# Turning the inverse softmax sums of a pair of heads with an eight-column operand, and spreading them over partitions by DMA

## The chip, the cores and the metric

The kernel runs on one core of one Trainium2 chip. The metric is the device time of one execution in microseconds (us), and the median of the runs is taken. The kernel is written by hand, engine by engine: TensorE (PE; its weight loads are shown apart as PEld), VectorE (DVE), ScalarE (ACT), GpSimd (POOL) and SyncE (SP), which here issues DMA transfers only. The engines wait for each other by semaphores.

## The reference

Eight sequences of 512 rows and 256 columns go through one layer: a layer norm, then a causal attention with a compressed key and value, a routed mixture of experts with a shared part, and the sum of all of them with the input.

```python
xn = layernorm(x)                                   # x [8, 512, 256]
norm_q, norm_kv = rmsnorm(xn @ W_cq), rmsnorm(xn @ W_ckv)
query, key = [nope | rotated rope parts of both], 16 heads
attn = softmax(causal(query @ key.T * scale))       # [8, 16, 512, 512]
out = (attn @ value) @ W_o                          # value = norm_kv @ W_dv
experts = sum of the 6 best of 32 gated FFNs of xn, weighted
shared = silu(xn @ sg) * (xn @ su) @ sd
return x + out + experts + shared
```

The softmax is divided by its row sums. The change is about how the inverse sums reach the place where they are multiplied in.

## The kernel before

The work runs in four stages: a projection of all sequences (up to about 200 us), `heads_first` (sequences 0 to 3, about 200 to 608 us), the experts on sorted rows (up to about 970 us) and `heads_last` (sequences 4 to 7, up to the end). Each of the two head stages has 4 sequences of 16 heads, and two heads are a pair, so there are 32 pairs in each stage and 64 in all.

A head stage is a software pipeline over heads. Each engine runs a `step(bt, g)` for head g, in an order that is written out by hand, and the parts of one head stand at fixed lags: the scores in step g (four products, one for each tile of 128 query rows; between them other work), `turn` one step later (ten PE transposes of 128x128 of the probabilities), the inverses of a pair's row sums two steps after its first head, `values` three steps after (the product of the turned probabilities with the compressed keys, which serve as values), `latent_norm` four steps after (the multiplication with the inverse sums, on DVE) and `latent_hi` and `latent_lo` five steps after (a split of the result in two parts for the output projection). The output projection, `piece`, stands in four of the eight even steps of a sequence. Tensors that begin with `f_` belong to `heads_first`, those with `l_` to `heads_last`. The two stages have the same code at other lines.

The row sums lie on the partitions of the query rows: for a pair, 128 partitions with 8 numbers each (two heads by four tiles). `latent_norm` wants them along the free axis, and the same number on each of the 64 partitions of a head. Before the change it is done like this. DVE takes the reciprocal of the 128x8 sums (`inverses`, L1303 and L1766). Then `spread_inverses` repeats each number 64 times, 128x512 in all (on POOL in `heads_first`, L1078, and on ACT in `heads_last`, L1688). In the odd step, just ahead of the values, PE turns this with four transposes (`turn_norms`, L1135 and L1573):

```python
for t in range(TT):
    mm = pe.transpose(norms_ps[:, t * P:(t + 1) * P],
                      spread[:, p % 2, t].rearrange("p i n -> p (i n)"), ident[:])
```

ACT copies the 128x512 result out of PSUM (`copy_norms`, L1236 and L1695), and DVE multiplies (`latent_norm`, L1315 and L1778). Other lines that the text speaks of: L1127 and L1565 are the scores, L1149 and L1587 the turn of the probabilities, L1164 and L1602 the values, L1224 and L1676 the exponentials on ACT (four to a head, with a read of the sum behind each), L1230 and L1683 the copy of the turned probabilities on ACT, L63 to L65 the products of the output projection and of the queries, and L1783 `latent_lo`.

SP runs along beside the steps: `during(b)` issues the loads of the next sequence's `nqt` and `nkv` and the store of the finished sequence, each behind a wait.

## Time and profile before

| | |
|---|---|
| median of 3 runs (lowest, highest) | 1384.87 us (1383.31, 1386.27) |
| span of the profiled execution | 1381.9 us |
| own time of the profiled execution | not listed; taken as span plus 3.0, the distance to the median |
| busy time of PE, PEld | 1291.0, 959.9 us |
| busy time of DVE, ACT, POOL | 844.4, 858.4, 617.0 us |

The busy time of an engine is an average over four stages with different limits, so for a change inside the head stages the windows in them count more than the table. Matmuls are pipelined: a row of the timeline that groups several of them ends later than the next group starts, so the cost of a group is read from the start of one to the start of the next.

### The profile page before, as it was taken

The page shows a single profiled execution, that of the slowest core. Times are in us where ns is not written, and L with a number is a line of the kernel's source. Part 1 is how long each engine was busy: PE and PEld are TensorE (multiplying, and loading weights), DVE is VectorE, ACT ScalarE, POOL GpSimd, SP SyncE. Part 2 cuts the span into 40 slices and gives each one's busy share as a digit, 9 for nine tenths or more (in the row PEclk, how much of TensorE's full clock was granted, in tenths as well). Part 3 has the DMA queues.
Part 4 walks back from the last instruction along what each step waited for, and adds up shares of the span by engine and source line. Part 5 has one row for each costly group of instructions (what it writes and reads, how often), then busy time and mean ns, then how long its engine had stood idle before and what let it go on. Part 6 is the DMA issues. An engine that isn't in the chain of part 4 may idle for free. (4 is left out here: it accounts for less than half of the span.)

```text
span 1381.9 us, 24599 instructions
## 1 busy us (share of the span) xinstructions
PE 1291.0 (93%) x7384; PEld 959.9 (69%) x7385; DVE 844.4 (61%) x3207; ACT 858.4 (62%) x2326; POOL 617.0 (45%) x542
## 2 busy tenths in 40 slices
PE   4999769999999999969999999997999999999997
PEld 3666446767777667757788888886667767777765
DVE  4587678777777677723333333333777777777774
ACT  1455427776677577635556656664777777777673
POOL 1111117777775777710000000001888888887820
PEclk9899979999999999999999999998999999999999
DMA  9977653333327422259976666664565665765510
GB/s 342 392 281 275 253 228 114 101 106 111 115 98 256 162 95 92 85 155 316 329 232 188 188 183 190 188 186 126 100 92 87 129 99 90 132 104 89 97 28 31
DMA packets 147284, 223.28 MB, mean 162 GB/s; under 512 B 13846, under 2 KB 128214, under 8 KB 142294
## 3 DMA queue, kind: packets, MB, share of 16 engines
q1 hardware_dynamic: 99350, 157.72, 33.9%
q0 software_dynamic: 36864, 53.50, 18.9%
q10 hardware_dynamic: 10944, 10.49, 2.6%
q8 instruction: 65, 1.06, 0.3%
q14 instruction: 61, 0.50, 0.1%
HBM read 105.27 MB, written 116.39 MB: 160 GB/s over the span
## 5 line engine op out<-in xcount | busy, mean ns | idle before, releaser
L1523 POOL DMA_INDIRECT l_sums<-sorted_y,slot_no x192 | 300.1, 1563 | 424.7 <-DMA l_sums<-base_dram 366.9
L1068 POOL DMA_INDIRECT sorted_x<-f_xn_row,slot_no x192 | 204.7, 1066 | 49.2 <-issue 44.5
L1224 ACT ACTIVATE f_prob<-f_prob,f_negmax 128x512 f32<-128x512 f32 (+3 forms) x256 | 142.6, 557 | 121.3 <-DVE f_negmax L1297 110.8
L2075 DVE SCALAR_TENSOR_TENSOR act_f<-hidden,rows_in,ps 128x96 f32<-128x96 f32 x224 | 70.5, 315 | 231.1 <-ACT hidden L2038 231.0
L1676 ACT ACTIVATE l_prob<-l_prob,l_negmax 128x512 f32<-128x512 f32 (+3 forms) x256 | 141.7, 555 | 104.9 <-DVE l_negmax L1760 97.2
L2000 PE MATMUL ps<-wgu_sb,xt_e 128*128 x896 | 184.2, 328 | 0.5 <-issue 0.4
L1565 PE MATMUL ps<-l_kt,l_qt 128*128 128x512 f32 (+3 forms) x512 | 170.5, 447 | 5.4 <-DVE l_qt L1751 4.8
L1127 PE MATMUL ps<-kt_s,f_qt 128*128 128x512 f32 (+3 forms) x512 | 170.8, 448 | 5.0 <-DVE f_qt L1288 4.4
L1297 DVE CUSTOM_DVE_ANT_0 f_prob<-ps,mask_add 128x512 f32<-128x512 f32 (+3 forms) x256 | 121.0, 486 | 83.5 <-issue 82.5
L1760 DVE CUSTOM_DVE_ANT_0 l_prob<-ps,mask_add 128x512 f32<-128x512 f32 (+3 forms) x256 | 121.0, 486 | 81.0 <-issue 79.7
L2000 PEld LDWEIGHTS ps<-wgu_sb,xt_e 128*128 128x128 f32 x896 | 139.9, 190 | 3.0 <-issue 2.0
L2018 PE MATMUL ps<-wd_sb,at 96*128 x448 | 139.3, 392 | 1.1 <-issue 0.6
L2046 ACT ACTIVATE rows_out<-ps 128x256 f32<-128x256 f32 x224 | 86.0, 384 | 81.4 <-PE ps L2018 81.3
L1127 PEld LDWEIGHTS ps<-kt_s,f_qt 128*128 128x128 f32 x512 | 82.7, 191 | 42.6 <-DVE f_negmax L1297 10.3
L1565 PEld LDWEIGHTS ps<-l_kt,l_qt 128*128 128x128 f32 x512 | 82.7, 191 | 42.5 <-DVE l_negmax L1760 11.9
L2033 ACT ACTIVATE xt_e<-ps 128x256 f32<-128x256 f32 x224 | 84.7, 378 | 19.2 <-PE ps L1989 19.1
L1989 PE MATMUL ps<-ident,rows_in 128*128 128x128 f32 x448 | 86.4, 274 | 7.6 <-DMA rows_in<-sorted_x 4.7
L2038 ACT ACTIVATE hidden<-ps 128x96 f32<-128x96 f32 x224 | 56.3, 251 | 51.4 <-PE ps L2000 51.4
L1989 PEld LDWEIGHTS ps<-ident,rows_in 128*128 128x128 f32 x448 | 62.1, 141 | 33.1 <-DMA rows_in<-sorted_x 8.2
L1587 PE MATMUL ps<-ident,l_prob 128*128 128x128 f32 x640 | 80.4, 273 | 1.6 <-ACT l_prob L1676 1.6
L1149 PE MATMUL ps<-ident,f_prob 128*128 128x128 f32 x640 | 80.4, 273 | 1.4 <-ACT f_prob L1224 1.4
L1149 PEld LDWEIGHTS ps<-ident,f_prob 128*128 128x128 f32 x640 | 73.9, 141 | 8.0 <-ACT f_pt L1230 1.6
(194 smaller groups left out, 2660.6 us busy)
## 6 DMA issues: line engine op xcount, KB each, us to landing
sorted_x<-zeros SPq DMA_DIRECT2D x14, 2304.0 KB, 9.8
rows_in<-sorted_x SPq DMA_DIRECT2D x112, 288.0 KB, 3.1
sorted_y<-rows_out SPq DMA_DIRECT2D x112, 256.0 KB, 2.1
wgu_sb<-in_wgu SPq DMA_DIRECT2D x16, 384.0 KB, 5.2
x_in<-in_x SPq DMA_DIRECT2D x8, 512.0 KB, 10.3
xn_dram<-xn SPq DMA_DIRECT2D x8, 512.0 KB, 4.0
base_dram<-x_in SPq DMA_DIRECT2D x8, 512.0 KB, 2.9
nqt_dram<-nqt_out SPq DMA_DIRECT2D x8, 512.0 KB, 3.9
```

The lines of the kernel that those rows point to most:

```text
L1068: pool.indirect_dma_start(sorted_x, bass.IndirectOffsetOnAxis(ap=slot_no[:, t, k:k + 1], axis=0), xn_row[buf][:], None).then_inc(scattered ...
L1127: mm = pe.matmul(s_ps[k % 2][:, 0:w], qt[g // 2 % 2][g % 2][:, n * P:w], kt_s[:, b, 0:w], start=True, stop=True)
L1149: mm = pe.transpose(pt_ps[:, at:at + P], prob[:, g % 2, qt_no, kt_no * P:(kt_no + 1) * P], ident[:])
L1224: act.activation(prob[:, i, qt, 0:w], prob[:, i, qt, 0:w], ACT.Exp, bias=negmax[:, i, qt:qt + 1], scale=-1.0, accum_out=rowsum[:, g // 2 % ...
L1297: dve.tensor_tensor_reduce(prob[:, i, qt, 0:w], s_ps[k % 2][:, 0:w], mask[:, S - w:S], -1.0, -MASKED, ALU.add, ALU.min, negmax[:, i, qt:qt ...
L1523: pool.indirect_dma_start(sums[n % NSUM][:, t, :], None, sorted_y, bass.IndirectOffsetOnAxis(ap=slot_no[:, TT * GROUPS[n] + t, k:k + 1], a ...
L1565: mm = pe.matmul(s_ps[k % 2][:, 0:w], qt[g // 2 % 2][g % 2][:, n * P:w], kt[b - HB][:, 0:w], start=True, stop=True)
L1676: act.activation(prob[:, i, qt, 0:w], prob[:, i, qt, 0:w], ACT.Exp, bias=negmax[:, i, qt:qt + 1], scale=-1.0, accum_out=rowsum[:, g // 2 % ...
L1760: dve.tensor_tensor_reduce(prob[:, i, qt, 0:w], s_ps[k % 2][:, 0:w], mask[:, S - w:S], -1.0, -MASKED, ALU.add, ALU.min, negmax[:, i, qt:qt ...
L1989: mm = pe.transpose(xt_ps[par][:, kc * P:(kc + 1) * P], rows_in[j // 2 % AHEAD][:, par, kc * P:(kc + 1) * P], ident[:])
L2000: mm = pe.matmul(gu_ps[1 - par], xt[1 - par][:, kc, :], wgu_sb[kc][:, bass.ds(owner, 1), :].rearrange("p a f -> p (a f)"), start=kc == 0, ...
L2018: pe.matmul(y_ps[1 - par], at[1 - par][:], wd_sb[:, bass.ds(owner, 1), :].rearrange("p a h -> p (a h)"), start=True, stop=True)\
```

## The change

The inverses are turned before they are repeated, and the repetition is done by transfers. `rinv` becomes a pair of 128x8 buffers. `turn_norms` is one transpose with the 128x8 operand; its result is 8 rows of 128 in PSUM, in columns behind the turned probabilities. It stands in the even step, behind the turn of the probabilities and ahead of the last scores of the step. `copy_norms` copies these 8x128 numbers to SBUF on ACT, in the even step behind the exponentials of the third tile. SP then runs `spread_norms`: a store of the 8x128 numbers (4 KB) to DRAM, a wait for that store, and two loads that repeat one head's 512 numbers over 64 partitions each (128 KB written by each). `latent_norm` waits for these loads. `norms` has two buffers. `spread_inverses` is gone on both engines, and with it the wait of `queries` on the copy. `inverses` stands ahead of `latent_norm` in `between`.

SP's program becomes a `step` in the same pipeline as the other engines, since `spread_norms` has its place in each even step: the other loads and stores stand at fixed steps, and the stores of weights that `heads_first` keeps for later are spread over the steps of sequence 2 (`keep`).

```diff
@@ heads_first (heads_last has the same edits)
-    rinv = sb("f_rinv", [P, 2, 2, TT])
-    spread = sb("f_spread", [P, 2, TT, 2, KVR])
+    rinv = [sb(f"f_rinv{i}", [P, 2 * TT]) for i in range(2)]
+    norm_row = [sb(f"f_norm_row{i}", [2 * TT, P]) for i in range(2)]
-    norms = room_c.sb("f_norms", [P, S])
+    norms = [room_c.sb("f_norms0", [P, S]), sb("f_norms1", [P, S])]
-    norms_ps = ps[:, 0, :]
+    norms_ps = pt_ps[:, PT_W:PT_W + P]
@@ SP
+            def spread_norms(b, p):
+                n = NP_ * b + p
+                sp.wait_ge(norms_copied, n + 1)
+                if n > 1:
+                    sp.wait_ge(lat_normed, n - 1)
+                sp.dma_start(norm_dram[p % 2].rearrange("i (t n) -> (i t) n", n=P), norm_row[p % 2][:]).then_inc(norms_stored, 16)
+                sp.wait_ge(norms_stored, 16 * (n + 1))
+                for i in range(2):
+                    sp.dma_start(norms[p % 2][i * KVR:(i + 1) * KVR, :],
+                                 norm_dram[p % 2, i:i + 1].to_broadcast([KVR, S])).then_inc(norms_loaded[p % 2], 16)
...
+            def step(bt, g):
+                b, last = bt.now, bt.last
+                if g % 2 == 0 and bt.back(g, 2):
+                    c, h = bt.back(g, 2)
+                    spread_norms(c, h // 2)
...
+                if b == KEEP and g < NH:
+                    keep(g)
...
-            during(0)
-            during(1)
-            for k in range(2):
-                sp.dma_start(wq_dram[k], wq_s[k][:].bitcast(F32)).then_inc(kept, 16)
-                sp.dma_start(wvo_dram[k], wvo_s[k][:].bitcast(F32)).then_inc(kept, 16)
...
+            pipeline(step)(sp)
@@ POOL (in heads_last the same on ACT)
-            def spread_inverses(b, p):
-                pool.wait_ge(rinv_ready, NP_ * b + p + 1)
...
@@ PE
             def turn_norms(b, p):
-                pe.wait_ge(q_abs, min(NH * b + 2 * p + 6, NH * HB))
-                pe.wait_ge(spread_ready, NP_ * b + p + 1)
-                for t in range(TT):
-                    mm = pe.transpose(norms_ps[:, t * P:(t + 1) * P],
-                                      spread[:, p % 2, t].rearrange("p i n -> p (i n)"), ident[:])
-                mm.then_inc(norms_turned, 1)
+                pe.wait_ge(rinv_ready, NP_ * b + p + 1)
+                if NP_ * b + p > 0:
+                    pe.wait_ge(norms_copied, NP_ * b + p)
+                pe.transpose(norms_ps[0:2 * TT, :], rinv[p % 2][:], ident[:]).then_inc(norms_turned, 1)
...
                 if par == 1 and bt.back(g, 3):
                     b, h = bt.back(g, 3)
-                    turn_norms(b, h // 2)
                     values(b, h // 2)
                 if g < NH:
                     scores(bt.now, g, 2)
                 if bt.back(g, 1):
                     turn(*bt.back(g, 1))
+                if par == 0 and bt.back(g, 2):
+                    b, h = bt.back(g, 2)
+                    turn_norms(b, h // 2)
                 if g < NH:
                     scores(bt.now, g, 3)
@@ ACT
             def copy_norms(b, p):
                 act.wait_ge(norms_turned, NP_ * b + p + 1)
-                act.wait_ge(lat_normed, NP_ * b + p)
-                act.activation(norms[:], norms_ps, ACT.Copy).then_inc(norms_copied, 1)
+                if NP_ * b + p > 1:
+                    act.wait_ge(norms_loaded[p % 2], 32 * ((NP_ * b + p) // 2))
+                act.activation(norm_row[p % 2][:], norms_ps[0:2 * TT, :], ACT.Copy).then_inc(norms_copied, 1)
@@ DVE
             def latent_norm(b, p):
...
-                dve.wait_ge(norms_copied, NP_ * b + p + 1)
-                dve.tensor_tensor(lat[:, p % 2, :], o_ps, norms[:], ALU.mult).then_inc(lat_normed, 1)
+                dve.wait_ge(norms_loaded[p % 2], 32 * ((NP_ * b + p) // 2 + 1))
+                dve.tensor_tensor(lat[:, p % 2, :], o_ps, norms[p % 2][:], ALU.mult).then_inc(lat_normed, 1)
```

On PE, in the middle of `heads_first`, one even step and the values of the odd step behind it stand like this before the change (`f_qt_1879` and `f_qt_1880` are the queries of two heads):

```order
L1149 MATMUL ps<-ident,f_prob 128x128 x10
L1127 MATMUL ps<-kt_s,f_qt_1879 128x128
L1127 MATMUL ps<-kt_s,f_qt_1880 128x512
L1127 MATMUL ps<-kt_s,f_qt_1880 128x384
L1135 MATMUL ps<-ident,f_spread 128x128 x4
L1164 MATMUL ps<-f_pt,f_nkv 64x512 x2
```

The same place on PE with the change (the scores are L1143 there, the turn L1163, the values L1178):

```order
L1163 MATMUL ps<-ident,f_prob 128x128 x10
L1151 MATMUL ps<-ident,f_rinv 8x128
L1143 MATMUL ps<-kt_s,f_qt_1879 128x128
L1143 MATMUL ps<-kt_s,f_qt_1880 128x512
L1143 MATMUL ps<-kt_s,f_qt_1880 128x384
L1178 MATMUL ps<-f_pt,f_nkv 64x512 x2
```

The four transposes between scores and values are gone, and one transpose with eight output rows stands three products earlier, between a transpose and a score.

On ACT, the same even step of `heads_first` before the change (the rows with `f_prob` are the exponentials):

```order
L1224 ACTIVATE f_prob,f_rowsum<-f_prob,f_negmax 128x384
L1224 ACTIVATE f_prob,f_rowsum<-f_prob,f_negmax 128x256
L1230 ACTIVATE f_pt<-ps 128x768
L1224 ACTIVATE f_prob,f_rowsum<-f_prob,f_negmax 128x128
L1224 ACTIVATE f_prob,f_rowsum<-f_prob,f_negmax 128x512
L1224 ACTIVATE f_prob,f_rowsum<-f_prob,f_negmax 128x384
L1236 ACTIVATE f_norms<-ps 128x512
```

And with the change:

```order
L1240 ACTIVATE f_prob,f_rowsum<-f_prob,f_negmax 128x384
L1240 ACTIVATE f_prob,f_rowsum<-f_prob,f_negmax 128x256
L1253 ACTIVATE f_norm_row<-ps 8x128
L1246 ACTIVATE f_pt<-ps 128x768
L1240 ACTIVATE f_prob,f_rowsum<-f_prob,f_negmax 128x128
L1240 ACTIVATE f_prob,f_rowsum<-f_prob,f_negmax 128x512
L1240 ACTIVATE f_prob,f_rowsum<-f_prob,f_negmax 128x384
```

The copy of 128x512 behind the exponentials of the odd step is gone, and a copy of 8x128 stands in the even step, ahead of the copy of the turned probabilities.

On SP, the rows of one sequence of `heads_last` before the change are five issues:

```order
L1497 DMA l_nqt<-nqt_dram 128x1024
L1499 DMA l_nkv<-nkv_dram 128x256
L1501 DMA l_nqt<-nqt_dram 128x1024
L1503 DMA l_nkv<-nkv_dram 128x256
L1492 DMA out<-l_res 128x4x256
```

With the change, a part of a sequence of `heads_last` on SP, with the semaphores that each row waits for (`l_norms_20222` and `l_norms_20223` are the two buffers):

```order
L1520 DMA norm_dram<-l_norm_row 8x128 [waits lat_normed,norms_copied]
L1523 DMA l_norms_20222<-norm_dram 64x512 [waits norms_stored]
L1523 DMA l_norms_20222<-norm_dram 64x512
L1541 DMA l_nkv<-nkv_dram 128x256 [waits pv_ready]
L1520 DMA norm_dram<-l_norm_row 8x128 [waits lat_normed,norms_copied]
L1523 DMA l_norms_20223<-norm_dram 64x512 [waits norms_stored]
L1523 DMA l_norms_20223<-norm_dram 64x512
```

Three issues for each pair have come in between, and SP stands still at the second of them until the store has landed; the older loads now wait behind these.

## Rows read from the trace of the kernel before

**Rows 1.** The page, busy us (share of the span) and instructions of each engine.
```profile
PE 1291.0 (93%) x7384; PEld 959.9 (69%) x7385; DVE 844.4 (61%) x3207; ACT 858.4 (62%) x2326; POOL 617.0 (45%) x542
```

**Rows 2.** Windows in both head stages: us; PE, PEld, DVE, ACT, POOL busy; clock; DMA.
```profile
300.00:350.00 50.00, 50.00 (x299) 35.72 (x298) 38.12 (x142) 34.79 (x90) 37.02 (x41) 1.00 0.32 106
1050.00:1100.00 50.00, 49.26 (x296) 35.42 (x295) 37.28 (x138) 37.26 (x92) 41.78 (x28) 1.00 0.60 96
```

**Rows 3.** Timeline of PE in `heads_last`: start us, us, engine, line, operation, count.
```profile
1063.22 0.59 PE L1565 MATMUL ps<-l_kt,l_qt 128*128 128x256 f32 x2
1063.66 1.25 PE L1587 MATMUL ps<-ident,l_prob 128*128 128x128 f32 x10
1064.75 1.89 PE L1565 MATMUL ps<-l_kt,l_qt 128*128 128x128 f32 x6
...
1066.48 0.60 PE L1573 MATMUL ps<-ident,l_spread 128*128 128x128 f32 x4
1067.01 2.37 PE L1602 MATMUL ps<-l_pt,l_nkv 128*64 128x512 f32 x16
1069.31 0.70 PE L1565 MATMUL ps<-l_kt,l_qt 128*128 128x256 f32 x2
1069.85 1.26 PE L1587 MATMUL ps<-ident,l_prob 128*128 128x128 f32 x10
```

**Rows 4.** Timeline of PE's weight loads, same stretch; [idle before <-releaser].
```profile
1063.44 1.23 PEld L1587 LDWEIGHTS ps<-ident,l_prob 128*128 128x128 f32 x10
...
1069.31 0.30 PEld L1565 LDWEIGHTS ps<-l_kt,l_qt 128*128 128x128 f32 x2 [0.17 <-issue]
```

**Rows 5.** Timeline of PE at narrower operands, in the experts and in the projection.
```profile
800.44 0.27 PE L2010 MATMUL ps<-ident,act_f 128*96 128x128 f32 x1
800.55 0.60 PE L2018 MATMUL ps<-wd_sb,at 96*128 x2
...
180.47 0.27 PE L575 MATMUL ps<-ident,owner_f 128*2 128x128 f32 x1 [0.66 <-DVE owner_f L797]
```

**Rows 6.** A group by line on ACT: count | busy us, mean ns | idle before.
```profile
L2038 ACT ACTIVATE hidden<-ps 128x96 f32<-128x96 f32 x224 | 56.3, 251 | 51.4 <-PE ps L2000 51.4
```

**Rows 7.** Timeline of one pair in `heads_first`, on ACT, PE and DVE.
```profile
304.51 0.19 ACT L1224 ACTIVATION_READ_ACCUMULATOR f_prob<-f_prob,f_negmax 128x1 f32 x1
304.72 0.81 ACT L1230 ACTIVATE f_pt<-ps 128x768 f32<-128x768 f32 x1
...
306.34 2.38 PE L1164 MATMUL ps<-f_pt,f_nkv 128*64 128x512 f32 x16
...
312.22 0.69 DVE L1315 TENSOR_TENSOR f_lat<-ps,f_norms 128x512 f32<-128x512 f32 x1
```

**Rows 8.** Timeline of one pair in `heads_last`, on ACT and DVE.
```profile
1076.72 0.19 ACT L1676 ACTIVATION_READ_ACCUMULATOR l_prob<-l_prob,l_negmax 128x1 f32 x1
...
1083.93 0.69 DVE L1778 TENSOR_TENSOR l_lat<-ps,l_norms 128x512 f32<-128x512 f32 x1
```

**Rows 9.** DMA issues: count, KB of each, median us from issue to landing.
```profile
rows_in<-sorted_x SPq DMA_DIRECT2D x112, 288.0 KB, 3.1
sorted_y<-rows_out SPq DMA_DIRECT2D x112, 256.0 KB, 2.1
...
nkv_dram<-nkv_out SPq DMA_DIRECT2D x8, 128.0 KB, 3.7
...
kvs_bc<-in_kvscale SPq DMA_DIRECT2D x1, 32.0 KB, 5.1
```

**Rows 10.** Timeline of the last pair of `heads_last`: turn of the probabilities, product.
```profile
1363.51 1.28 PE L1587 MATMUL ps<-ident,l_prob 128*128 128x128 f32 x10 [1.57 <-ACT l_prob L1676]
...
1368.17 0.69 DVE L1778 TENSOR_TENSOR l_lat<-ps,l_norms 128x512 f32<-128x512 f32 x1 [0.80 <-PE ps L1602]
```

**Rows 11.** Timeline of the last pair of `heads_first`: turn of the probabilities, product.
```profile
589.79 1.28 PE L1149 MATMUL ps<-ident,f_prob 128*128 128x128 f32 x10 [1.40 <-ACT f_prob L1224]
...
595.53 0.69 DVE L1315 TENSOR_TENSOR f_lat<-ps,f_norms 128x512 f32<-128x512 f32 x1 [3.73 <-PE ps L1164]
```

More of the change, by code:

```diff
@@ L1257, in step @@
                     exps(bt.now, g, 1)
-                if par == 1 and bt.back(g, 3):
-                    b, h = bt.back(g, 3)
-                    copy_norms(b, h // 2)
                 if par == 1 and bt.back(g, 5):
@@ L1265, in step @@
                     exps(bt.now, g, 2)
+                if par == 0 and bt.back(g, 2):
+                    b, h = bt.back(g, 2)
+                    copy_norms(b, h // 2)
                 if bt.back(g, 1):
@@ L1335, in between @@
                     queries_sum(bt.now, p, 1)
+                if bt.back(g, 2):
+                    b, h = bt.back(g, 2)
+                    inverses(b, h // 2)
                 if bt.back(g, 4):
@@ L1338, in between @@
                     latent_norm(b, h // 2)
-                if bt.back(g, 2):
-                    b, h = bt.back(g, 2)
-                    inverses(b, h // 2)
             def step(bt, g):
@@ L1377, in heads_last @@
 def heads_last(nc, ctx, sem, last, mask, nqt_dram, nkv_dram, base_dram, sorted_y,
-               slot_no, ident, done, ps, out, weights):
+               slot_no, ident, done, ps, out, weights, norm_dram):
     def sb(name, shape, dt=F32):
@@ L1420, in heads_last @@
     s_ready, max_ready, exp_done = done.s_ready, done.max_ready, done.exp_done
[L1421 removed]
+    rinv_ready, norms_stored, norms_loaded = done.rinv_ready, done.norms_stored, done.norms_loaded
     pv_ready, lat_normed = done.pv_ready, done.lat_normed
@@ L1506, in _, with spread_norms @@
-            for b in range(HB, B - 1):
-                during(b)
+            def spread_norms(b, p):
+                n = NP_ * b + p
+                sp.wait_ge(norms_copied, n + 1)
+                if n > NP_ * HB + 1:
+                    sp.wait_ge(lat_normed, n - 1)
+                sp.dma_start(norm_dram[p % 2].rearrange("i (t n) -> (i t) n", n=P), norm_row[p % 2][:]).then_inc(norms_stored, 16)
+                sp.wait_ge(norms_stored, 16 * (n + 1))
+                for i in range(2):
+                    sp.dma_start(norms[p % 2][i * KVR:(i + 1) * KVR, :],
+                                 norm_dram[p % 2, i:i + 1].to_broadcast([KVR, S])).then_inc(norms_loaded[p % 2], 16)
@@ new lines, in step @@
+            def step(bt, g):
+                b, last = bt.now, bt.last
+                if g % 2 == 0 and bt.back(g, 2):
+                    c, h = bt.back(g, 2)
+                    spread_norms(c, h // 2)
+                if g == 2 and last is not None:
+                    sp.wait_ge(pv_ready, NP_ * last + NP_)
+                    sp.dma_start(nkv[1][:], nkv_dram[last + 1]).then_inc(nkv_loaded[1], 16)
+                if g == QUART + 1 and b + 1 < B:
+                    sp.wait_ge(q_ready, 2 * (NP_ * b + QUART))
+                    sp.dma_start(nqt[0][:].bitcast(F32), nqt_dram[b + 1]).then_inc(nqt_loaded[0], 16)
+                if g == 2 * QUART - 1 and last is not None:
+                    store_out(last)
+                if g == 2 * QUART + 2 and b + 1 < B:
+                    sp.wait_ge(pv_ready, NP_ * b + QUART)
+                    sp.dma_start(nkv[0][:], nkv_dram[b + 1]).then_inc(nkv_loaded[0], 16)
+                if g == NH - 3 and b + 1 < B:
+                    sp.wait_ge(q_ready, 2 * (NP_ * b + NP_))
+                    sp.dma_start(nqt[1][:].bitcast(F32), nqt_dram[b + 1]).then_inc(nqt_loaded[1], 16)
@@ L1508, in _ @@
+            pipeline(step)(sp)
             store_out(B - 1)
@@ L1640, in step @@
                     turn(*bt.back(g, 1))
+                if par == 0 and bt.back(g, 2):
+                    b, h = bt.back(g, 2)
+                    turn_norms(b, h // 2)
                 if g < NH:
@@ L1716, in step @@
                     exps(bt.now, g, 1)
-                if par == 0 and bt.back(g, 2):
-                    b, h = bt.back(g, 2)
-                    spread_inverses(b, h // 2)
-                if par == 1 and bt.back(g, 3):
-                    b, h = bt.back(g, 3)
-                    copy_norms(b, h // 2)
                 if par == 1 and bt.back(g, 5):
@@ L1727, in step @@
                     exps(bt.now, g, 2)
+                if par == 0 and bt.back(g, 2):
+                    b, h = bt.back(g, 2)
+                    copy_norms(b, h // 2)
                 if bt.back(g, 1):
@@ L1805, in between @@
                     queries_sum(bt.now, p, 1)
+                if bt.back(g, 2):
+                    b, h = bt.back(g, 2)
+                    inverses(b, h // 2)
                 if bt.back(g, 4):
@@ L1808, in between @@
                     latent_norm(b, h // 2)
-                if bt.back(g, 2):
-                    b, h = bt.back(g, 2)
-                    inverses(b, h // 2)
             def step(bt, g):
```

124 lines of the change are left out of this document (57 added, 67 removed).

## The prediction

> **What bounds the kernel now.** The first view is the page's table of engines: PE is busy for 1291.0 of 1381.9 us, and no other engine reaches two thirds [rows 1]. That is an average over stages, so the windows come next. In the middle of `heads_first` PE is busy for all of 50.00 us at clock 1.00, in the middle of `heads_last` for 49.26 of 50, at the same clock, while DVE, ACT and POOL have a sixth or more of their time free [rows 2]. So in both stages that the change touches the end is set by PE, instruction behind instruction, and an edit is worth what it takes from PE's queue; work taken from ACT and POOL is worth nothing by itself. The third view is PE's timeline around one pair, read from start to start. The reader is to see there that PE changes between operands of 128 columns and of 64 (the values), and that this costs time of its own [rows 3]. The last views are the timelines of a pair across the engines, which give the time that a transfer may take without being noticed, and the table of DMA issues, which prices transfers.
>
> **What goes from PE.** The turn of the probabilities starts at 1063.66 and the scores behind it at 1064.75: ten transposes in 1.09 us, 0.109 each [rows 3]. Four of them go for each pair: 4 x 0.109 = 0.436 us.
>
> **What comes to PE.** One transpose of 128 columns streamed, with an operand of eight columns: 0.109. The question is what stands around it. The four turns of the inverses start at 1066.48 and the values at 1067.01, 0.53 later, where four transposes take 0.436: 0.094 are lost between an operand of 128 columns and one of 64. On the way back, the score product of 256 columns behind the values (one instruction, two records) takes from 1069.31 to 1069.85, 0.54, while the same product elsewhere takes from 1063.22 to 1063.66, 0.44 [rows 3]. The 0.10 has a visible cause: weights are normally loaded ahead (the turn's begin at 1063.44, its products at 1063.66), but those behind the values begin at 1069.31, together with their product [rows 4]. So leaving a narrow operand costs 0.10 for the late weights, and I assume as much as on entering, 0.094, for the change itself, which no row shows apart. The other row to hold against it is the turn with 96 columns: at 800.44, next product at 800.55, 0.11 later, no loss at all [rows 5]. Whether eight columns behave like 64 or like 96 is therefore open between two ends: 0.109 a pair (like 96), and 0.109 + 0.094 + 0.094 + 0.10 = 0.397 (like 64). I take the second: eight columns are further from 96 than 64 are, and it is narrowness that should make the difference. The pair then gains 0.436 - 0.397 = 0.039 on PE, and 64 pairs 2.5 us; by the first end it would be 0.327 a pair, 20.9 us.
>
> The Trainium skill speaks against the change here: its page TensorEngine Tiling (Array Packing), section Key Properties, says that a change of the tiling mode, not merely of the tile, drains TensorE. By it the eight-column turn adds two such changes to the two around the values. The trace agrees as far as it goes (the 0.53 and 0.54 above); it does not show where the border between the modes lies, and by the page alone the sum would be the one that I take.
>
> **What goes and comes elsewhere.** The two operations of 128x512 for each pair (`spread_inverses` on POOL or ACT, `copy_norms` on ACT) go. Both lie beside a PE that is never idle, so their going is counted at nothing. The copy of 8x128 comes to ACT; its nearest row is a copy of 128x96 out of PSUM, 251 ns [rows 6], taken as 0.25. It stands ahead of the copy of the turned probabilities, which now starts at 304.72, lasts 0.81 and so ends at 305.53, while the values that need it start at 306.34 [rows 7]: 0.25 of 0.81 us of cover is used. If that cover were gone, each pair would pay up to 0.25 us, 16 us in all. DVE does the same as before, with the reciprocal ahead of the product; neutral.
>
> **The chain of transfers.** Copy, store, wait, two loads, `latent_norm`. In `heads_first` the exponentials of the third tile end at 304.70, the copy then at 304.95, and the product starts at 312.22 [rows 7]: 7.3 us are there for the transfers. In `heads_last` the same rows are 1076.91, 1077.16 and 1083.93 [rows 8]: 6.8 us. The price: nothing in the trace is a store of 4 KB, so from issue to landing it lies between nothing and the 2.1 us of a 256 KB store in the experts, and the loads of 128 KB between nothing and the 3.1 us of a 288 KB load there [rows 9]. Together 5.2 us, the upper end of the ordinary price; I take the price to be near it rather than near nothing, since a small transfer saves bytes and not the way. It is below 6.8, so the chain is hidden for all pairs but the last of each stage, and it costs nothing there. On SP three issues for each pair come in, and behind the wait for the store stand loads of `nqt` and `nkv` for the next sequence and the stores of results; they are wanted steps later, a step from turn to turn being 6.2 us here [rows 3], and a store takes 2.1. The engines behind: nobody on SP's queue is on the path.
>
> **The two tails.** The last pair of a stage has no other heads to hide behind. In `heads_last` its turn starts at 1363.51 and the product at 1368.17 [rows 10]. With the change: ten transposes 1.09, the eight-column turn 0.20 (with one change), the copy 0.25, so the store is issued at 1365.05 or a little later; with 5.2 for the transfers the product could start at 1370.3, with half of it at 1367.7, so no later than before. The bounds are 0 and +2.1; I take the middle, +1.0, and all of it reaches the end, since only the last `piece` and the store are behind it. In `heads_first` the turn starts at 589.79 and the product at 595.53 [rows 11]; with the change the store is issued at 591.3 and the loads land by 596.5 at the latest, so between -0.6 (by the shorter way from turn to product of the other tail, 4.66 + 0.45 against 5.74) and +1.0: I take +0.3.
>
> **Sum.** -2.5 + 1.0 + 0.3 = -1.2 us on the profiled 1381.9, so 1380.7. Its own time is not listed; the median of the runs lies 3.0 above its span, so I forecast 1383.7, against a median before of 1384.9. What this kernel's measurement can tell from no change is about 0.2%, 2.8 us; the forecast is inside it.
>
> **Rivals.** *No change of shape (gain).* The eight-column turn behaves like the one of 96 columns: then 64 x 0.327 = 20.9 us go, and with the tails +1.3 the time is 1365.3. For it: one row without a loss [rows 5]. Against it: the row is wider than 64. Chance 0.15. *Half the price.* The change drains twice (0.094 each) but the weights behind the turn come ahead as usual: the pair gains 0.436 - 0.297 = 0.139, 8.9 us in all, 1377.3. For it: the weights behind the values are late after 16 products, not after one. Chance 0.12.
>
> *The loads come late (slower).* `latent_norm` then waits on DVE, and behind it stand the maxima of the next scores, then the exponentials, then PE. It decides from 7.3 us in `heads_first` and 6.8 in `heads_last`. For it: two transfers of the kernel's opening took 3.7 for a store of 128 KB and 5.1 for a repeating load of only 32 KB [rows 9], together 8.8, and the DMA share in `heads_last` is 0.60 [rows 2]. That would be 1.5 and 2.0 us late, 32 x 1.5 + 32 x 2.0 = 112 us, some 1497. Against it: both were issued among the loads with which the kernel opens, one of them once; the transfers of the experts, 112 of each, took 5.2 together. Chance 0.12, half of it for a mild form of 0.1 to 0.2 us a pair, 6 to 13 us, up to 1397.
>
> *The turn takes two passes (slower).* The f32 score product of 256 columns leaves two records, 0.22 for each, (1063.66 - 1063.22) / 2; a transpose of 128 columns leaves one of 0.109 [rows 3], so the product goes through twice and the transpose once. If the narrow turn were done as an ordinary f32 product, it would cost 0.109 more, 64 x 0.109 = 7.0 us, 1390.7. Against it: the turn of two columns at 180.47 left one record, of the same 0.27 us as the turn of 96 columns [rows 5]. Chance 0.06. The Trainium skill bears on this: on the same page, section Restrictions, it says that column tiling disables the transpose mode for f32 inputs. No run here shows it so far.
>
> **How the numbers follow.** The forecast case, narrow operands at the full price with hidden transfers, has the other 0.55; its own range is 1379 to 1389 (the tails between -0.6 and +3.1, and the price of leaving, 0.194, uncertain by 0.05, which is 3.2 us). The range of 8 in 10 takes in both gains and the two passes, and the mild lateness in part: 1363 to 1393. It leaves out the full lateness, half of the mild one, and what lies beyond the ends. Faster by over 0.2%: both gains, 0.27, and a fifth of the forecast case, 0.11: 0.38. Slower: 0.12 + 0.06 and 0.04 of the forecast case: 0.22. Same: 0.40.
>
> **What the profile will show.** Right: the turn with eight columns followed by a score product 0.3 us or more later, its weights loaded together with the product; the values entered at the same loss as before; PE busy for all of the windows; `latent_norm` without idle time put down to a DMA but for the last pair of each stage; the store and the loads landing within 5.2 us together. Wrong, and how: the next score starts 0.11 behind the turn (the large gain), two records to a turn (two passes), or idle time of DVE ahead of `latent_norm` with a DMA as its releaser in the middle of a stage (the loss). The forecast is most exposed at the price of the narrow turn, where 0.1 us a pair is 6.4 us, and there no row of this kernel shows an operand between 2 and 64 columns with neighbours close on both sides.

## The result, and the profile after

The changed kernel takes 1367.72 us (median of 4 runs, 1365.49 to 1371.73), beside 1385.57 for the kernel before on the same chip: 0.988 of it, with a 95% interval of 0.986 to 0.990. The forecast was 1383.7, the range 1363 to 1393; what came is near the rival "no change of shape", which stood at 1365.3 with a chance of 0.15.

The profiled execution has a span of 1365.0 us, 16.9 less than before. The page's table of engines:

```profile
PE 1272.1 (93%) x7193; PEld 937.3 (69%) x7193; DVE 849.5 (62%) x3207; ACT 823.8 (60%) x2294; POOL 591.4 (43%) x510
```

The windows in the middle of both stages:

```profile
300.00:350.00 50.00, 49.91 (x298) 35.33 (x297) 39.21 (x145) 34.65 (x93) 34.69 (x40) 1.00 0.39 131
1040.00:1090.00 50.00, 49.26 (x290) 34.63 (x289) 38.03 (x140) 35.17 (x91) 41.78 (x28) 1.00 0.71 127
```

The columns are those of [rows 2]. PE is still what bounds both stages, busy for 49.91 and 49.26 of 50 us: the gain is work taken from its queue, 1291.0 - 1272.1 = 18.9 us of its busy time [rows 1]. With the transfers the DMA share goes from 0.32 to 0.39 and from 0.60 to 0.71. Now the place on which the forecast rested, PE's timeline in `heads_last` (L1622 is the turn of the probabilities, L1610 that of the inverses, L1602 the scores, L1637 the values):

```profile
1040.72 1.25 PE L1622 MATMUL ps<-ident,l_prob 128*128 128x128 f32 x10
1041.82 0.27 PE L1610 MATMUL ps<-ident,l_rinv 128*8 128x128 f32 x1
1041.92 1.89 PE L1602 MATMUL ps<-l_kt,l_qt 128*128 128x128 f32 x6
1043.75 2.37 PE L1637 MATMUL ps<-l_pt,l_nkv 128*64 128x512 f32 x16
```

The weight loads in the same stretch:

```profile
1041.71 0.09 PEld L1610 LDWEIGHTS ps<-ident,l_rinv 128*8 128x8 f32 x1
1041.82 0.53 PEld L1602 LDWEIGHTS ps<-l_kt,l_qt 128*128 128x128 f32 x4
```

The reader is to see two differences. The ten transposes take 1041.82 - 1040.72 = 1.10 us (1.09 before), so nothing is lost on the way into the narrow operand; and the score behind it starts 1041.92 - 1041.82 = 0.10 later, with its weights loaded at 1041.82, ahead of it. The turn of eight columns costs one transpose and nothing around it: 0.327 us less for each pair, where the forecast had 0.039.

The table of DMA issues, for the loads that are new:

```profile
f_norms<-norm_dram SPq DMA_DIRECT2D x64, 128.0 KB, 3.0
l_norms<-norm_dram SPq DMA_DIRECT2D x64, 128.0 KB, 3.3
```

The groups by line of the products that wait for them (count | busy us, mean ns | idle before, releaser):

```profile
L1810 DVE TENSOR_TENSOR l_lat<-ps,l_norms 128x512 f32<-128x512 f32 x32 | 20.8, 651 | 3.9 <-DMA l_norms<-norm_dram 3.9
L1335 DVE TENSOR_TENSOR f_lat<-ps,f_norms 128x512 f32<-128x512 f32 x32 | 20.6, 643 | 4.6 <-DMA f_norms<-norm_dram 4.6
```

And the timeline of one chain in the middle of `heads_last`, on SP and DVE:

```profile
1042.61 0.27 SPq L1520 DMA_DIRECT2D norm_dram<-l_norm_row  x1
1044.96 1.09 SPq L1523 DMA_DIRECT2D l_norms<-norm_dram  x2
...
1050.73 0.64 DVE L1810 TENSOR_TENSOR l_lat<-ps,l_norms 128x512 f32<-128x512 f32 x1
```

The chain is hidden: of the 3.9 and 4.6 us that DVE waits for the loads, nearly all is one wait in each stage, the last pair's (three more in `heads_last` are 0.7 us together), and the product at 1050.73 has no idle time ahead of it. The timeline of the last pairs, in the two tails, first in `heads_first` and then in `heads_last` (a tail is what follows the last turn of the probabilities):

```profile
580.41 1.28 PE L1163 MATMUL ps<-ident,f_prob 128*128 128x128 f32 x10 [1.40 <-ACT f_prob L1240]
587.03 0.69 DVE L1335 TENSOR_TENSOR f_lat<-ps,f_norms 128x512 f32<-128x512 f32 x1 [4.61 <-DMA f_norms<-norm_dram]
...
1343.36 1.28 PE L1622 MATMUL ps<-ident,l_prob 128*128 128x128 f32 x10 [1.57 <-ACT l_prob L1713]
1345.08 0.27 SPq L1520 DMA_DIRECT2D norm_dram<-l_norm_row  x1
1345.80 3.93 PE L1637 MATMUL ps<-l_pt,l_nkv 128*64 128x512 f32 x16 [1.05 <-ACT l_pt L1720]
1350.15 0.69 DVE L1810 TENSOR_TENSOR l_lat<-ps,l_norms 128x512 f32<-128x512 f32 x1 [3.16 <-DMA l_norms<-norm_dram]
```

Where the time went can be read from the first and the last of the transposes that turn the probabilities. Their starts, in `heads_first` and `heads_last`, before and then with the change (durations in ns, then the first and last start in us):

```profile
L1149 PE MATMUL ps<-ident,f_prob x640: 272/273/301, 202.7 to 590.8; 128*128 128x128 f32 x160
L1587 PE MATMUL ps<-ident,l_prob x640: 272/273/300, 973.7 to 1364.5; 128*128 128x128 f32 x160
...
L1163 PE MATMUL ps<-ident,f_prob x640: 272/273/300, 202.5 to 581.4; 128*128 128x128 f32 x160
L1622 PE MATMUL ps<-ident,l_prob x640: 272/273/299, 963.8 to 1344.4; 128*128 128x128 f32 x160
```

And the last addition of `heads_first` on DVE, before and with the change:

```profile
606.92 0.69 DVE L1329 TENSOR_TENSOR f_res<-ps,f_res 128x512 f32<-128x512 f32 x1 [3.26 <-PE ps L65]
...
599.14 0.69 DVE L1349 TENSOR_TENSOR f_res<-ps,f_res 128x512 f32<-128x512 f32 x1 [3.26 <-PE ps L65]
```

From first to last transpose `heads_first` takes 388.1 us before and 378.9 now, `heads_last` 390.8 and 380.6: 9.2 + 10.2 = 19.4 us are gained, of the 64 x 0.327 = 20.9 that every pair together would give. The tails give back 4.9 of them. From the start of its last turn to its last addition `heads_first` took 606.92 - 589.79 = 17.1 us and takes 599.14 - 580.41 = 18.7 [rows 11]; from its last turn to the end of the span `heads_last` took 1381.9 - 1363.51 = 18.4 and takes 1365.0 - 1343.36 = 21.6 [rows 10]. In the last tail the values take 3.93 us where they took 2.37 in the middle of the stage: the clock had fallen (0.63 in the window from 1346 to 1350). The rest of the 16.9 us is 2.2 in the experts, from that last addition to the first transpose of `heads_last` (366.8 before, 364.6 now), and 0.2 in the projection. No run here shows why; in the changed kernel run again the experts' stretch is 365.7, and in the other runs it lies between 364.1 and 369.4.

### The profile page after: what moved, and what is told of

The parts are those of the page before. It is cut to its first block and busy times, and to the rows that moved or that the text cites. A ratio compares the mean times of both kernels' runs of the same rounds, so it can differ in the third digit from the quotient of the medians.

```text
span 1365.0 us, 24449 instructions
## 1 busy us (share of the span) xinstructions
PE 1272.1 (93%) x7193; PEld 937.3 (69%) x7193; DVE 849.5 (62%) x3207; ACT 823.8 (60%) x2294; POOL 591.4 (43%) x510
## 5 line engine op out<-in xcount | busy, mean ns | idle before, releaser
L1562 POOL DMA_INDIRECT l_sums<-sorted_y,slot_no x192 | 303.2, 1579 | 421.2 <-DMA l_sums<-base_dram 363.0
L1095 POOL DMA_INDIRECT sorted_x<-f_xn_row,slot_no x192 | 201.3, 1049 | 49.2 <-issue 44.7
L1143 PE MATMUL ps<-kt_s,f_qt 128*128 128x512 f32 (+3 forms) x512 | 171.3, 447 | 8.1 <-DVE f_qt L1305 7.0
L1602 PE MATMUL ps<-l_kt,l_qt 128*128 128x512 f32 (+3 forms) x512 | 170.3, 447 | 5.1 <-DVE l_qt L1780 4.5
L1143 PEld LDWEIGHTS ps<-kt_s,f_qt 128*128 128x128 f32 x512 | 82.4, 191 | 47.2 <-DVE f_negmax L1314 13.7
L1602 PEld LDWEIGHTS ps<-l_kt,l_qt 128*128 128x128 f32 x512 | 82.5, 191 | 42.8 <-DVE l_negmax L1789 13.7
L1622 PE MATMUL ps<-ident,l_prob 128*128 128x128 f32 x640 | 80.4, 273 | 1.6 <-ACT l_prob L1713 1.6
L1163 PE MATMUL ps<-ident,f_prob 128*128 128x128 f32 x640 | 80.4, 273 | 1.4 <-ACT f_prob L1240 1.4
L1622 PEld LDWEIGHTS ps<-ident,l_prob 128*128 128x128 f32 x640 | 73.8, 141 | 8.1 <-ACT l_pt L1720 1.7
```

The costliest lines, as they stand in the source:

```text
L1095: pool.indirect_dma_start(sorted_x, bass.IndirectOffsetOnAxis(ap=slot_no[:, t, k:k + 1], axis=0), xn_row[buf][:], None).then_inc(scattered ...
L1143: mm = pe.matmul(s_ps[k % 2][:, 0:w], qt[g // 2 % 2][g % 2][:, n * P:w], kt_s[:, b, 0:w], start=True, stop=True)
L1562: pool.indirect_dma_start(sums[n % NSUM][:, t, :], None, sorted_y, bass.IndirectOffsetOnAxis(ap=slot_no[:, TT * GROUPS[n] + t, k:k + 1], a ...
L1602: mm = pe.matmul(s_ps[k % 2][:, 0:w], qt[g // 2 % 2][g % 2][:, n * P:w], kt[b - HB][:, 0:w], start=True, stop=True)
L1622: mm = pe.transpose(pt_ps[:, at:at + P], prob[:, g % 2, qt_no, kt_no * P:(kt_no + 1) * P], ident[:])
```

## The experiments

The theory after the result: a transpose costs 0.109 us whatever its width, because only an ordinary product with a narrow operand changes the shape of the array; 64 x 0.327 us are gained in the stages; and the tails give back some 5 us, for the transfers and the clock. Rivals: the width alone decides, and 64 columns lie on the other side of a border than eight; the copies taken off ACT and POOL made part of the gain; the tails are a matter of the clock alone, or of the transfers alone. Ratios are to the kernel before on the same chip, with 95% intervals.

**A turn of 64 columns.**

```diff
-    rinv = [sb(f"f_rinv{i}", [P, 2 * TT]) for i in range(2)]
+    rinv = [sb(f"f_rinv{i}", [P, 64]) for i in range(2)]
...
-                pe.transpose(norms_ps[0:2 * TT, :], rinv[p % 2][:], ident[:]).then_inc(norms_turned, 1)
+                pe.transpose(norms_ps[0:64, :], rinv[p % 2][:], ident[:]).then_inc(norms_turned, 1)
...
```

> The changed kernel with the inverses in a tile of 64 columns, 56 of them zeros, so that the turn has an operand of 64 columns as the values have. Theory (a transpose costs 0.109 us whatever its width; what is lost around the values belongs to the values): as the changed kernel, 0.988 of before, some 1368. Rival (an operand of 64 columns costs a change of shape on the way in and out, and eight columns escape it for another reason): 0.094 + 0.194 = 0.288 us more for each of 64 pairs, 18.4 us, some 1386. In the trace the product behind the turn starts 0.11 us after it by the theory, 0.20 to 0.40 by the rival.

Measured: 1368.96 us, 0.988 (0.985 to 0.990). PE's timeline of this kernel (L1612 is the turn, L1604 the scores):

```profile
1042.78 1.25 PE L1624 MATMUL ps<-ident,l_prob 128*128 128x128 f32 x10
1043.88 0.27 PE L1612 MATMUL ps<-ident,l_rinv 128*64 128x128 f32 x1
1043.98 1.89 PE L1604 MATMUL ps<-l_kt,l_qt 128*128 128x128 f32 x6
```

Again 1.10 and 0.10. The width of a transpose's operand makes no difference here, at 8, at 128 (the ten turns, 0.11 each) and at the values' own 64 columns.

**An ordinary product of eight columns.**

```diff
-                pe.transpose(norms_ps[0:2 * TT, :], rinv[p % 2][:], ident[:]).then_inc(norms_turned, 1)
+                pe.matmul(norms_ps[0:2 * TT, :], rinv[p % 2][:], ident[:], start=True, stop=True).then_inc(norms_turned, 1)
```

> The changed kernel with the turn done as an ordinary f32 product with the identity, with the same operand of eight columns, in place of a transpose. Theory (a product with a narrow operand changes the shape, a transpose doesn't): one pass more, 0.109, and 0.29 for the changes on both sides, 0.40 for each of 64 pairs, 25 us, some 1393. Rival (the loss around the values has nothing to do with a narrow product, but with two of them side by side or with what they wait for): only the second pass, 7.0 us, some 1375.

Measured: 1392.53 us, 1.0045 (1.0027 to 1.0064): 24.8 more than the changed kernel, where the theory had 25 and the rival 7. The same place in its timeline, and the weight loads there:

```profile
1068.43 1.25 PE L1622 MATMUL ps<-ident,l_prob 128*128 128x128 f32 x10
1069.61 0.39 PE L1610 MATMUL ps<-ident,l_rinv 128*8 128x128 f32 x2
1069.93 2.00 PE L1602 MATMUL ps<-l_kt,l_qt 128*128 128x128 f32 x6
1071.85 2.37 PE L1637 MATMUL ps<-l_pt,l_nkv 128*64 128x512 f32 x16
...
1069.61 0.10 PEld L1610 LDWEIGHTS ps<-ident,l_rinv 128*8 128x8 f32 x2 [0.17 <-issue]
1069.93 0.52 PEld L1602 LDWEIGHTS ps<-l_kt,l_qt 128*128 128x128 f32 x4 [0.22 <-issue]
```

All the terms of the forecast are here, and each has about its size. The turn ahead of the product takes 1.18 in place of 1.09; the product leaves two records; the scores start 0.32 behind it, two passes of 0.109 and 0.10 more; and the six records of scores take 1.92 where they took 1.83 in the changed kernel, their first weights being loaded at 1069.93, together with their product. So the price of a narrow product was right, and a transpose doesn't pay it. That a wide product pays nothing either is seen in the changed kernel, where the scores, ordinary products of 128 columns, start 0.10 behind a transpose.

**Three of the four turns left out of the kernel before.**

```diff
-                for t in range(TT):
+                for t in range(1):
                     mm = pe.transpose(norms_ps[:, t * P:(t + 1) * P], ...
```

> The kernel before with only the first of the four turns of the repeated inverses; the sums of three quarters of the rows are left unturned. No transfers are added, and ACT and POOL keep their copies. Theory (the gain is three transposes off PE for each pair, and the tails gave some of it back): 64 x 0.327 = 20.9 us, some 1364 to 1365, a little below the changed kernel. Rival (a part of the gain came from the copies taken off ACT and POOL): less gain, for half of it some 1375.

Measured: 1370.88 us, 0.989 (0.985 to 0.992). The time lies between the two expectations, and the interval, some 1365 to 1374 us, reaches the first and stops just short of the second. It gains as much as the changed kernel, within the intervals, with ACT and POOL as busy as before (858.4 and 618.2 us on its page), so most of the gain doesn't need the relief of ACT and POOL; a small part may. The four runs spread from 1367.8 to 1375.3, and the profiled one is the longest. In it the two stages gain 7.5 and 8.3 us, measured as above, where the changed kernel gained 9.2 and 10.2. Its tails take 20.2 and 21.6 us, 3.0 and 3.2 more than in the kernel before, though no transfer was added to them. Its last values:

```profile
1354.19 4.07 PE L1602 MATMUL ps<-l_pt,l_nkv 128*64 128x512 f32 x16 [0.79 <-ACT l_pt L1683]
```

The clock had fallen here too (0.50 in the window from 592 to 594, 0.54 from 1361 to 1364). So a fallen clock can lengthen a tail by as much as the changed kernel lost, without a transfer.

**The turn of eight columns done twice.**

```diff
+                pe.transpose(norms_ps[0:2 * TT, :], rinv[p % 2][:], ident[:])
                 pe.transpose(norms_ps[0:2 * TT, :], rinv[p % 2][:], ident[:]).then_inc(norms_turned, 1)
```

> The changed kernel with the turn of the eight columns done twice. Theory (PE issues without a gap in both stages, so what stands in its queue is what counts): 64 x 0.109 = 7.0 us more, some 1375. Rival (with less work in it PE has gaps now, where one more transpose is hidden): no difference, some 1368.

Measured: 1375.81 us, 0.994 (0.991 to 0.996): 8.1 more than the changed kernel, where 7.0 was expected. PE has no gap there in which one more transpose of 0.109 us could hide, and each 0.1 us in a pair is worth some 6.4.

**The last pair of each stage without the wait for the transfers.**

```diff
+                use = p - 1 if NP_ * b + p == NP_ * HB - 1 else p
-                dve.wait_ge(norms_loaded[p % 2], 32 * ((NP_ * b + p) // 2 + 1))
-                dve.tensor_tensor(lat[:, p % 2, :], o_ps, norms[p % 2][:], ALU.mult).then_inc(lat_normed, 1)
+                dve.wait_ge(norms_loaded[use % 2], 32 * ((NP_ * b + use) // 2 + 1))
+                dve.tensor_tensor(lat[:, p % 2, :], o_ps, norms[use % 2][:], ALU.mult).then_inc(lat_normed, 1)
...
```

The transfers still run; SP waits for them at the end of the stage.

> The changed kernel, with the last pair of each stage multiplied by the inverse sums of the pair before it, which are there already, so that the two tails wait for no transfer; the result of these two pairs is therefore another. Theory (the tails are longer because PE's clock fell, not because of the transfers): 0 to 1.5 us less, some 1367. Rival (the chain of transfers sets both tails): the 1.6 us that the first tail grew by and the 3.2 of the second come back, some 1363.

Measured: 1362.41 us, 0.984 (0.981 to 0.986), 5.3 below the changed kernel. The time is the rival's, but the trace bears it out for one tail only. The last product of `heads_first`, then the last values and the last product of `heads_last`:

```profile
586.38 0.69 DVE L1337 TENSOR_TENSOR f_lat<-ps,f_norms 128x512 f32<-128x512 f32 x1 [2.90 <-PE ps L1179]
...
1342.51 3.82 PE L1640 MATMUL ps<-l_pt,l_nkv 128*64 128x512 f32 x16 [1.05 <-ACT l_pt L1723]
1346.44 0.69 DVE L1814 TENSOR_TENSOR l_lat<-ps,l_norms 128x512 f32<-128x512 f32 x1 [2.73 <-PE ps L1640]
```

The tail of `heads_first`, measured as above, takes 14.9 us in place of 18.7: there the wait for the transfers was the cause, in part through the clock, which stayed at 1.00 with it gone (windows from 585 to 595). In `heads_last` no transfer is waited for, and yet the tail takes 21.2 us in place of 21.6, since the values are slow, 3.82, and the product waits for them. So neither the clock alone nor the transfers alone explain both tails.

**PE kept busy in the tails.**

```diff
+            def fill(n):
+                for _ in range(n):
+                    pe.transpose(ps[:, 0, 0:P], ident[:], ident[:])
...
+                if g == NH:
+                    fill(13)
                 if bt.back(g, 1):
                     turn(*bt.back(g, 1))
...
```

> The changed kernel with transposes of the identity into an unused bank wherever PE waits in the two tails: 13 ahead of the last turn, 8 behind it, 38 and 22 ahead of the last output projection, 7 between its halves and 10 ahead of the experts, as many as the waits in the trace have room for. Theory (the granted clock falls to half in the tails, where PE stands still, and the products behind are then slower): the clock stays at 1.00 and 3 to 7 us come back, some 1361 to 1365. Rival (the tails are set by transfers and other engines, and the clock falls on its own): nothing, or a loss of 1 to 3 us, 1368 to 1371.

Measured: 1365.44 us, 0.986 (0.983 to 0.988). The clock did as expected. Windows of the tail of `heads_first` in the changed kernel (the last columns are granted clock, DMA share and GB/s):

```profile
585.00:590.00 5.00, 0.35 (x6) 0.16 (x1) 0.69 (x1) 0.63 (x1) 1.26 (x1) 0.78 0.89 280
590.00:595.00 5.00, 5.00 (x24) 4.88 (x24) 0.00 (x0) 0.00 (x0) 0.00 (x0) 0.54 0.03 7
```

The same windows of the kernel with PE kept busy:

```profile
585.00:590.00 5.00, 5.00 (x47) 4.43 (x44) 0.66 (x1) 0.00 (x0) 0.66 (x1) 1.00 0.53 141
590.00:595.00 5.00, 3.34 (x29) 3.13 (x28) 0.03 (x1) 0.63 (x1) 1.26 (x1) 1.00 0.45 147
```

In the changed kernel PE is busy for 0.35 of 5 us while the loads are under way, and in the next window the clock is 0.54, nearly its lower level of 1.2 GHz: 24 records in 5.00 us. With transposes in the wait it is 1.00 in both. But the time moves by 2.3 us only, short of the 3 to 7 of the theory, and the intervals overlap; the two tails take 17.9 and 20.4 us, 0.8 and 1.3 less than in the changed kernel. The chain is still there, and a part of what the clock gives back is waited for.

A fallen clock is not the changed kernel's alone. A window in the first tail of the kernel before:

```profile
599.00:601.00 2.00, 2.00 (x11) 2.00 (x11) 0.00 (x0) 0.00 (x0) 0.00 (x0) 0.50 0.00 0
```

**A longer chain.**

```diff
+                for k in range(3):
+                    sp.dma_start(norm_dram[p % 2]..., norm_row[p % 2][:]).then_inc(norms_stored, 16)
+                    sp.wait_ge(norms_stored, 16 * (3 * n + k + 1))
```

> The changed kernel with the store of the eight rows and the wait for it done three times. One store and its wait take some 1.4 us in the trace, so the chain gets 2.8 longer, some 8 us from copy to loads, against 7.3 and 6.8 us of room. Theory (the rival of late loads has its point of decision where the room ends): 0.5 to 1.2 us late less some 0.4 of room on DVE, for 64 pairs 6 to 50 us more, some 1374 to 1418, with DVE idle ahead of its product in the middle of a stage. Rival (there is more room than these rows show): only the tails grow, 2.8 us each, some 1373.

Measured: 1435.55 us, 1.034 (1.031 to 1.037), beyond the upper end of the expectation. The waits of DVE inside the two stages (us, times, longest):

```profile
DVE f_lat L1336 <- DMA f_norms<-norm_dram: 21.1, 18, 3.6
...
DVE l_lat L1812 <- DMA l_norms<-norm_dram: 63.4, 28, 5.3
```

The timeline of one chain of `heads_last` on SP and DVE:

```profile
1103.74 4.65 SPq L1522 DMA_DIRECT2D norm_dram<-l_norm_row  x3
1109.52 1.09 SPq L1525 DMA_DIRECT2D l_norms<-norm_dram  x2
1114.21 0.69 DVE L1812 TENSOR_TENSOR l_lat<-ps,l_norms 128x512 f32<-128x512 f32 x1 [2.50 <-DMA l_norms<-norm_dram]
```

Three stores with their waits took 5.8 us here, 1.9 each and not 1.4, and the whole chain 10.5, of which DVE waited for 2.5: room for 8.0. So the rival of late loads is real and its point of decision lies somewhat later than the rows put it. The changed kernel's chain shown above, 1042.61 to 1044.96 and 3.3 more to landing, takes some 5.7 us of the 8.1 that are there, so it passed the point by about 2.5, and by less in the three pairs of `heads_last` that waited.

**The changed kernel again, and the old way for the last pair alone.** Three kernels were run on one chip. The first is the changed kernel itself.

> The changed kernel itself, beside the two that follow and on the same chip. Expected: 0.988 of before, some 1368. Its two tails are expected with a clock below 1.00 for a part of them, since they had one in nearly all kernels tried that let PE stand still there.

Measured: 1366.89 us, 0.988 (0.986 to 0.990).

The second keeps the old way (repeat, four turns, copy) for the last pair of each stage:

```diff
             def spread_norms(b, p):
                 n = NP_ * b + p
+                if n == final:
+                    return
...
             def turn_norms(b, p):
                 pe.wait_ge(rinv_ready, NP_ * b + p + 1)
+                if NP_ * b + p == final:
+                    pe.wait_ge(spread_ready, 1)
+                    for t in range(TT):
+                        mm = pe.transpose(ps[:, 0, t * P:(t + 1) * P], spread[:, t].rearrange("p i n -> p (i n)"), ident[:])
+                    mm.then_inc(norms_turned, 1)
+                    return
...
```

> The changed kernel, with the last pair of each stage alone done in the way of the kernel before: the sums repeated on ACT, four turns on PE, a copy of 128x512; no transfer in the two tails. Theory (the tails grew by the chain of transfers, and by the clock that falls while PE waits for them): latent_norm 4.7 us behind the start of the last turn in place of 6.6 and 6.8, so 2 us less in each tail and some products at the full clock, 4 to 6 us in all, 1362 to 1364. Rival (the tails are set by the clock alone): 0 to 1 us less, 1367 to 1368.

Measured: 1360.05 us, 0.983 (0.981 to 0.985), 6.8 below the changed kernel beside it and 24.0 below the kernel before: with the next one the fastest of all, a little beyond what was expected. The timeline of its last tail, on PE and DVE:

```profile
1340.35 1.28 PE L1661 MATMUL ps<-ident,l_prob 128*128 128x128 f32 x10 [1.57 <-ACT l_prob L1752]
1342.54 2.37 PE L1676 MATMUL ps<-l_pt,l_nkv 128*64 128x512 f32 x16 [0.46 <-ACT l_pt L1759]
1345.02 0.69 DVE L1866 TENSOR_TENSOR l_lat<-ps,l_norms 128x512 f32<-128x512 f32 x1 [0.80 <-PE ps L1676]
```

A window in this tail (the third number from the end is the granted clock):

```profile
1345.00:1350.00 5.00, 2.76 (x23) 2.79 (x24) 1.38 (x2) 0.63 (x1) 0.00 (x0) 1.00 0.00 0
```

The product starts 4.67 us behind the last turn, where it was 6.79 in the changed kernel, the values take 2.37 us, not 3.93, and the clock stays at 1.00 in this tail, which takes 18.0 us. The tail of `heads_first` takes 16.0, though the clock did fall in it (0.50 in the window from 588 to 590).

The third adds the transposes of the identity to it.

> The same, and with transposes of the identity where PE still waits in the tails (13 ahead of the last turn, 5 behind it, 22 and 16 ahead of the last output projection, 6 between its halves, 10 ahead of the experts). Theory (both causes add up): the clock stays at 1.00, the tails take some 16.5 and 14.1 us in place of 20.4 and 17.3, 7 us less than the changed kernel, some 1361, the fastest of all. Rival (with the chain gone PE waits too briefly for the clock to fall): as the kernel without the transposes.

Measured: 1360.74 us, 0.983 (0.981 to 0.985): no difference to the kernel without them. With the transfers gone from the tails, keeping PE busy there gives nothing that can be measured in the time; in the profiled execution the first tail takes 14.7 us, 1.4 less than without them, and the last 18.0, the same.

This kernel beside the one with the transfers and with PE kept busy shows what the transfers alone cost, since the clock is 1.00 in the tails of both. The last turn and the last addition of `heads_first`, with the transfers and then without:

```profile
581.41 1.28 PE L1167 MATMUL ps<-ident,f_prob 128*128 128x128 f32 x10
599.32 0.69 DVE L1359 TENSOR_TENSOR f_res<-ps,f_res 128x512 f32<-128x512 f32 x1 [3.26 <-PE ps L65]
...
580.55 1.28 PE L1178 MATMUL ps<-ident,f_prob 128*128 128x128 f32 x10
595.20 0.69 DVE L1387 TENSOR_TENSOR f_res<-ps,f_res 128x512 f32<-128x512 f32 x1 [3.26 <-PE ps L65]
```

That is 17.91 and 14.65 us, 3.3 apart; in `heads_last` it is 20.4 and 18.0, 2.4 apart. Each of these is one execution.

## Why the prediction was off where it was

The measured time lies inside the range of 1363 to 1393, but this is owed to the width of the range, which was drawn to take in a rival held for 0.15. The forecast case itself, 1383.7 with a range of its own of 1379 to 1389, missed by 16 us, and its mechanism failed at one step.

**What bounds the kernel: right.** PE set both stages before and after, and the copies taken off ACT and POOL were worth little: with them back in place, in the run with one turn, the gain was the same within the intervals, and 3.6 us less in the stages of one execution. PE was not quite without idle time, as assumed: in `heads_first` of the kernel before it waited once, 2.5 us, for POOL's repetition.

**What goes from PE: right.** Four transposes of 0.109 us; one more of them in each pair cost 8.1 us, near the 7.0 of 64 x 0.109.

**What comes to PE: the step that failed.** "I take the second: eight columns are further from 96 than 64 are, and it is narrowness that should make the difference." It wasn't narrowness. The two rows held against each other differed in two ways: the values are narrow, and they are ordinary products; the 96 columns are wide, and they are a transpose. I put the difference down to the first. The run of 64 columns and the run with the product part the two: a transpose pays nothing at 8 or at 64 columns, a product of eight columns pays some 0.09 on entering, 0.10 on leaving and 0.09 for late weights, near the two prices that I had read from the rows around the values and the third, on leaving, that I had assumed. The mispriced term is 0.288 us a pair, 18.4 us for 64 pairs. The forecast span, 1380.7, and the measured one, 1365.0, are 15.7 apart: these 18.4, less 1.5, since the stages gained 19.4 and not 20.9, less 3.6, since the tails gave back 4.9 and not 1.3, plus 2.4 in experts and projection that no run explains.

The Trainium skill's rule on drains (TensorEngine Tiling (Array Packing), Key Properties) agrees with the losses around the product of eight columns and doesn't reach the transposes. On the same page of the Trainium skill, section Restrictions says that column tiling disables the transpose mode for f32 inputs; this would fit a transpose that is done on the whole array whatever its width, with no change of the mode to pay, though it doesn't say so. The prediction had this sentence before it and drew from it the rival of two passes alone. No run here looks into the array.

**The chain of transfers: hidden as forecast, at a price about its upper end.** It takes 5.1 us in the last tail (1345.08 to 1350.15) and some 5.7 in the chain shown from the middle of `heads_last`, where 5.2 was the upper end; the room there is 8.1, more than the 6.8 of the forecast.

**The tails: mis-sized.** I wrote that the price lies near its upper end and then took the middle of the bounds for both tails, +1.0 and +0.3. From the last turn to the product it is 6.62 in place of 5.74 us in `heads_first` (+0.9, within the bounds) and 6.79 in place of 4.66 in `heads_last` (+2.1, the upper bound itself). What no term had was the clock, which falls in the tails and slows the products there, so that the tails lost 1.6 and 3.2 us to their ends. The runs show both causes and don't part them in the changed kernel itself: at a clock of 1.00 the transfers alone cost 3.3 and 2.4 us, a fallen clock alone made tails as long with one turn and no transfers, and where both are there the tail is not longer by their sum. Where in a tail the clock falls differs from one run's profile to the next, and no run here shows what decides it.

**The rivals.** Late loads cost much, as was said: with a chain of three stores, twice as long (10.5 us), DVE waited for 84.5 us inside the stages, and the kernel took 67.8 more than the changed one. The two passes didn't come for a transpose: one record in the trace.

## What to carry to other kernels

Before a price is carried from one instruction to another, list in how many ways the two rows differ; here width and kind went together, and a run of one kind at another width would have parted them. In a kernel bound by PE, a transpose should be done on the smallest operand, before anything is repeated, since its price here was one transpose at 8 columns as at 64 and 128, and the repeating can go to queues with some microseconds of room. What hides behind other work in the middle of a stage is exposed at its end: give the last round its own, shorter way, which was worth a further 6.8 us here.

## What was not expected of the hardware

A transpose with an operand of 8 or of 64 columns loses nothing around it (0.10 us to the next product), while an ordinary product of eight columns costs some 0.28 us beside its two passes.

The granted clock went to its lower level in the tail of the changed kernel after a stretch in which PE was busy for 0.35 of 5 us, and 47 records, most of them transposes of the identity, in the same stretch went with a clock of 1.00.

A store of 4 KB and the wait for it take about as long as transfers many times its size: 2.35 us from its issue at 1042.61 to the loads behind it at 1044.96, and 1.9 on average of three in a row, beside 2.1 for a store of 256 KB [rows 9].
